# A graph attention kernel: the loads of two weight matrices and the order of the first linear products

### What does this kernel compute?

```python
h = jnp.maximum(_layernorm(x, axis=-1), 0.0)
for l in range(2):
    m_left = einsum('bsh,oh->bso', h, W_left[l])
    m_right = einsum('bsh,oh->bso', h, W_right[l])
    u_left = einsum('bih,bjh->bij', h, m_left) / sqrt(H)
    u_right = einsum('bih,bjh->bij', h, m_right) / sqrt(H)
    u = u_left * triu(adj, 0) + u_right * swapaxes(triu(adj, 1), 1, 2)
    e = exp(u) * adj
    attention = e / (sum(e, axis=2, keepdims=True) + 1e-10)
    ctx = matmul(attention, einsum('bsh,oh->bso', h, W_lin[l]) + b_lin[l])
    h = relu(_layer_norm(ctx, ln_a[l], ln_b[l]))
out = x + h
```

### What does the change do?

SyncE no longer issues block 0 of layer 0's W_lin; ScalarE does, after its first activation (`touch_root`) has ended. W_left of layer 1 is issued ahead of the second group's adjacency and three row vectors. On TensorE, three of the warm products between the first two turns and the linear products go, the order within `first_linears` changes, and the turn of graph 3 comes one product earlier within `linear(0, 2)`. On VectorE the low half of block 0 is made before the low half of graph 0, and the high half of block 2 is made here and not on ScalarE; its low half goes from VectorE to GpSimd.

```diff
 load_x0(0)
 load_x0(1)
-load_lin0(0)
 load_lin0(1)
 load_x0(2)
...
     sp.dma_start(b_col[:, :], ln_b[0].rearrange("(c p) -> p c", p=128)).then_inc(vec_loaded, 16)
+for c in range(CH):
+    sp.wait_ge(lin0_lo[c], 1)
+load_raw(RAWS)
 load_adj(1)
 sp.dma_start(bias_row[:, 1], b_lin[1:2, :].to_broadcast([128, H])).then_inc(row_loaded, 16)
 sp.dma_start(a_row[:, :], ln_a[1:2, :].to_broadcast([128, H])).then_inc(row_loaded, 16)
 sp.dma_start(b_row[:, :], ln_b[1:2, :].to_broadcast([128, H])).then_inc(row_loaded, 16)
-for n in range(RAWS, len(WEIGHTS)):
-    if n == RAWS:
-        for c in range(CH):
-            sp.wait_ge(lin0_lo[c], 1)
-    else:
-        sp.wait_ge(weight_lo[n - RAWS], 1)
+for n in range(RAWS + 1, len(WEIGHTS)):
+    sp.wait_ge(weight_lo[n - RAWS], 1)
     load_raw(n)
...
 # TensorE, linear()
 for hs, ws in PASSES:
-    if i == 2 * CH and turn_within is not None:
-        x_turn(*turn_within)
...
     for c in range(CH):
+        if i == 2 * CH - 1 and turn_within is not None:
+            x_turn(*turn_within)
...
 # TensorE, first_linears()
 product(0, HI, HI, 0, start=True)
+pe.wait_ge(lin0_lo[0], 1)
+product(0, HI, LO, 0)
+wait_hT(0, HI, 1)
+product(1, HI, HI, 0, start=True)
+product(1, HI, LO, 0)
 wait_hT(0, LO, 0)
 product(0, LO, HI, 0)
-wait_hT(0, HI, 1)
-product(1, HI, HI, 0, start=True)
-pe.wait_ge(lin0_lo[0], 1)
-for b in range(2):
-    product(b, HI, LO, 0)
...
 # TensorE
 x_turn(0, 0)
-warm(2)
 x_turn(0, 1)
-warm(1)
 first_linears()
...
 # ScalarE
 touch_root()
+act.wait_ge(root_set, 1)
+act.dma_start(w_raw[:, 0, 0], W_lin_turned[0][0:128, :]).then_inc(lin0_loaded[0], 16)
...
 first_linear_weight(1)
 x_square_root(0, 2, 3)
-first_linear_weight(2)
 x_turn(0, 2)
...
 # VectorE
 first_linear_high(0)
+first_linear_weight(0)
 x_turn(0, 0)
-first_linear_weight(0)
 x_turn(0, 1)
 x_statistics(0, 2)
 x_moment(0, 2)
+first_linear_high(2)
 x_reciprocal(0, 2, 3, 3)
 x_normalise(2)
-first_linear_weight(2)
...
 # GpSimd
 first_linear_weight(1)
+first_linear_weight(2)
```

### What did one profiled run look like?

How to read it: one execution, slowest core, us unless ns; L and a number is a source line. 1 busy time by engine, 2 the same in 40 slices (tenths; PEclk the granted TensorE clock), 3 DMA queues, 4 the chain that set the end, 5 groups by cost and what they waited for, 6 DMA issues and landing times.

```text
span 122.6 us, 1900 instructions; the slowest of 8 cores (121.8 to 122.6 us)
## 1 busy us (share of the span) xinstructions
PE 114.0 (93%) x682; PEld 103.0 (84%) x682; DVE 93.7 (76%) x224; ACT 62.5 (51%) x131; POOL 9.5 (8%) x27
## 2 busy tenths in 40 slices
PE   6799999999997999999999999999999999999910
PEld 6688888788985888999988888999999999999700
DVE  0787589989447798876699989654968989688881
ACT  4144656686083834865444647637465314641640
POOL 6030000000000003000000030000002200020070
PEclk9999999999999999999999999999999999999996
DMA  3999986467940000000000000000000030300033
GB/s 98 187 271 273 253 221 147 88 102 162 296 176 5 5 0 0 0 0 0 0 5 0 0 0 0 0 0 5 0 0 3 0 128 5 128 0 0 7 122 128
DMA packets 8184, 8.63 MB, mean 70 GB/s; under 512 B 1264, under 2 KB 8176, under 8 KB 8176
## 3 DMA queue, kind: packets, MB, share of 16 engines
q1 hardware_dynamic: 8032, 8.33, 25.8%
q10 hardware_dynamic: 144, 0.20, 0.4%
HBM read 6.95 MB, written 1.57 MB: 70 GB/s over the span
## 4 chain that ended last, share of the span: by engine, by line
PE 84%; DVE 6%; DMA 3%; ACT 2%; issue 2%; POOL 1%; SPq 0%
PE bank L366 41%; PE bank L410 17%; PE bank L455 13%; PE bank L514 6%; DMA x_in<-in_x_dram 3%; PE bank L316 2%; PE bank L333 2%; PE bank L418 1%; DVE x_bn L831 1%; DVE hT L858 1%; ACT e_full L666 1%; DVE bank L1009 1%; DVE u_sum L915 0%; DVE em_full L922 0%; DVE z L1020 0%
## 5 line engine op out<-in xcount | busy, mean ns | idle before, releaser
L366 PE MATMUL bank<-hT,w 128*128 128x512 f32 (+1 forms) x270 | 53.6, 351 | 0.0
L366 PEld LDWEIGHTS bank<-hT,w 128*128 128x128 f32 x270 | 43.2, 188 | 6.3
L410 PE MATMUL bank<-w,hT 128*128 128x384 f32 x126 | 24.5, 341 | 0.0
L633 ACT ACTIVATE nT<-bank 128x512 fp32r<-128x512 f32 (+1 forms) x30 | 15.1, 510 | 13.6 <-PE bank L366 13.6
L410 PEld LDWEIGHTS bank<-w,hT 128*128 128x128 f32 x126 | 21.3, 188 | 0.5 <-ACT hT L596 0.5
L872 DVE TENSOR_TENSOR nT<-bank,nT 128x512 fp32r<-128x512 f32 (+1 forms) x30 | 17.1, 577 | 2.6 <-ACT nT L633 2.1
L455 PE MATMUL bank<-nT,hT 128*128 128x256 f32 x144 | 18.8, 284 | 0.0
L455 PEld LDWEIGHTS bank<-nT,hT 128*128 128x128 f32 x144 | 18.1, 191 | 0.4 <-DVE nT L872 0.2
L639 ACT ACTIVATE h_lin<-lin_full 128x384 fp32r<-128x384 f32 x15 | 7.8, 525 | 8.4 <-DVE lin_full L878 8.2
L514 PE MATMUL bank<-h_lin,expT 128*128 128x386 f32 (+1 forms) x48 | 10.3, 346 | 0.9 <-issue 0.7
L514 PEld LDWEIGHTS bank<-h_lin,expT 128*128 128x128 f32 x48 | 8.3, 188 | 2.2 <-issue 1.6
(11 more groups left out here) (85 smaller groups left out, 119.8 us busy)
## 6 DMA issues: line engine op xcount, KB each, us to landing
x_in<-in_x_dram SPq DMA_DIRECT2D x8, 192.0 KB, 7.8
w_raw<-in_L_gnn_W_left_dram SPq DMA_DIRECT2D x2, 576.0 KB, 10.5
w_raw<-in_L_gnn_W_right_dram SPq DMA_DIRECT2D x2, 576.0 KB, 12.3
out_dram<-z SPq DMA_DIRECT2D x3, 384.0 KB, 2.5
w_raw<-_L_gnn_W_lin_turned_dram SPq DMA_DIRECT2D x3, 192.0 KB, 4.8
w_raw<-_L_gnn_W_lin_turned_dram SPq DMA_DIRECT2D x1, 576.0 KB, 13.9
adjT<-in_adj_turned_dram SPq DMA_DIRECT2D x2, 256.0 KB, 6.4
adj_in<-in_adj_dram SPq DMA_DIRECT2D x2, 256.0 KB, 8.5
```

The costliest lines, as they stand in the source:

```text
L366: mm = pe.matmul(project_bank(k, first, end), w[ws][:, layer, m, o, c * 128:(c + 1) * 128], hT[g][hs][:, o, first * S:end * S], start=(i = ...
L410: mm = pe.matmul(linear_bank(t, b)[:, 0:H], hT[g][hs][:, c, b * S:(b + 1) * S], w[ws][:, layer, LIN, c, :], start=(i == 0 and not own_bias ...
L633: act.activation(nT[HI][:, c, first:end, m, :], project_bank(k, first, end).rearrange("p (b i) -> p b i", i=S), ACT.Copy).then_inc(project ...
```

### What were the times without the change?

| | before |
|---|---|
| time, median of 3 runs | 123.94 us (lowest 123.81) |
| profiled execution: its own time | 124.3 us |
| profiled execution: span of the slowest core | 122.6 us |
| TensorE busy | 114.0 us (93%) |
| VectorE busy | 93.7 us (76%) |
| ScalarE busy | 62.5 us (51%) |
| GpSimd busy | 9.5 us (8%) |
| mean granted TensorE clock, that core | 0.990 |

### What was expected?

TensorE was taken to bound the stretch the change touches; 0.7 us at the start plus 0.66 us at the later gap made 1.36 us, from 123.94 to 122.6 us, range 121.8 to 123.8.

### What happened to the run time?

The edit cost 2.7% of the run time.

The changed kernel takes 127.59 us against 123.95 us before (medians of 6 runs each). The ratio is 1.0266, with an interval of [1.0229, 1.0304]: slower by 3.3 us by the ratio and by 3.6 us by the two medians, where 1.3 us faster was forecast. Disturbed runs, slower on one die or far above the rest (of before the one at 132.6 us, of after the one at 127.65 us, of the kernel with the load put back the one at 145.23 us), are left out of the ratios.

A forecast was written before the change was run, and what follows sets the result against it.

The forecast's parts named there:

- The start: TensorE between first linear product and first projection: 1.4 us of gaps, half of them won by the change, 0.7 us.
- the strongest way to a slower time: W_lin's first block, issued later on a second queue, lands at 8 us; 125.1 us; slower was given chance 0.02.
- The price of the late load: At VectorE's cast of W_lin's first block: cast 1.8 us late, so 123.94 + 1.8 - 0.66 = 125.1 us.
- the later gap: TensorE's loss at 38.33 us, before the first context products: 0.66 us, gone once W_left of layer 1 lands earlier.
- The gain of the new order: At the start: block 0's low half first, GpSimd makes block 2's, batch 3's chain about 0.5 us forward; 0.7 us won.
- Three warm products as filler: On TensorE at the start: the three warm groups cut are filler; no time was put on them.

### Why was the prediction wrong?

**The main cause.** The kernel became slower because block 0 of W_lin, which ScalarE now issues at 2.34 us behind four loads of 192 KB, lands at 8.0 to 8.7 us on the eight cores; VectorE casts it at 8.74 us on the slowest core and not near 6.2 us, and TensorE stands 2.3 us. With that load put back in third place on SyncE's queue, and all else of the change kept, the kernel took 124.21 us (1.0007 of before); with the load alone moved it took 126.97 us (1.0239). The difference of the first to the change, 1.0266 - 1.0007, is 3.2 us: 2.1 us stay when products on zeros fill the gap and keep the clock up (126.31 us, 1.0177), and 1.1 us are the clock, which fell to 1.2 GHz.

**The start was to gain 0.7 us.** This was the step that failed. The forecast counted 1.4 us of gaps on TensorE between the first linear product and the first projection, put half of them as won, and took it for granted that block 0 would still be there when VectorE came to it. In its place the first projection started 4.1 us later on the slowest core (19.61 us and not 15.47 us). The late landing was told as the strongest way to a slower time, with nearly the right landing time (8 us). But it was left out of the sum and of the range, whose upper end of 123.8 us lies below the 125.1 us worked out for it, and all that is slower by over 2% was given a chance of 0.02. Two things that were to be had from the profile of before spoke for it. The issue rows put a landing at 7.2 us (4.8 us after an issue near 2.4 us), and that is 1 us past the need. And the cast of block 0 was already waiting on other cores than the one that was read. In the kernel before, the timeline of core 4 has

```profile
6.67 0.36 DVE L819 CAST w<-w_raw 128x384 fp32r<-128x384 f32 x1 [0.76 <-DMA w_raw<-_L_gnn_W_lin_turned_dram]
```

so the load had no slack where it was. Cores 1 and 5 waited too, 0.34 and 0.77 us.

**The price of the late load.** The prediction put it at 1.8 us for the wait alone, and at 125.1 us in all, with the 0.66 us of the later gap taken off. With the clock kept up the late load cost 2.1 us, so the wait was nearly right. What was left out is the clock, 1.1 us, and no gain of 0.66 us was there to be taken off. On the slowest core 14 products took 5.12 us, and 3.40 us in the kernel before. Core 7 of the same run kept 2.4 GHz after as long a gap, so the fall isn't certain on a core, but with eight cores one that falls sets the time.

**The gain of the new order, by itself.** It was put at half of the 1.4 us of gaps. With the load put back, the gain of all the rest together was nothing that can be measured (ratio 1.0007, interval [0.9986, 1.0029]). Giving block 2's low half to GpSimd was counted as 0.5 us off VectorE. It does leave VectorE, but block 2's cast came to VectorE in exchange (0.46 us), and GpSimd's 1.00 us subtraction then runs beside VectorE's normalisation of graph 2, which takes 1.12 us and not 0.48 us, and ends about 0.2 us after GpSimd does. So VectorE was rid of 0.55 us and took on 0.46 us and 0.64 us, and the turn of graph 2 came later (10.75 us at the median core, and 10.55 us before). With GpSimd held back until that normalisation had ended, the kernel took 123.81 us (0.9969), 0.4 us less than the 124.21 us with the load put back alone. The late load met the same overlap: a cast of block 0 that began beside GpSimd's subtraction took up to 1.15 us, and one alone 0.35 us. The lengthened casts ended about 0.2 us after GpSimd did, whether they had begun 0.3 or 0.9 us before its end. The Trainium skill has the mechanism (SBUF — State Buffer, "Who interferes with whom"): VectorE and GpSimd share a pair of SBUF ports as an exclusive lock, and tensor_scalar and cast can need it. The traces agree for both instructions.

**The later gap was to give 0.66 us.** This was TensorE's gap ahead of the first context products, which the earlier load of layer 1's W_left was to close. It was read on one core only. In the profiled run of before, core 3 loses 0.66 us ahead of its first context products, because W_left of layer 1 landed late (ScalarE waited 3.55 us for it); on the other seven cores the first context follows the projections with no gap, though ScalarE waits there too on five of them, 0.81 to 2.23 us. After the change the gap is gone on all cores. But the next slowest core of that run is only 0.4 us shorter (122.2 against 122.6 us), so no more than 0.4 of the 0.66 us were to be had even there; and that run took 124.3 us, where the median was 123.94 us: the earlier load evens out one slow core. No run had this part alone, so its worth by itself wasn't measured.

**Three warm products as filler.** The three products on zeros that were cut were said to be filler only. With them cut and the load put back, the clock stayed at 2.4 GHz (on the slowest core up to 50 us, on all eight up to 20 us), so while the load is in time this holds. With the load late it isn't shown: with the load alone moved, and the old order and all warm products in place, the clock fell on one core of eight, and in the whole change on seven.

### What carries over to other kernels?

While the first transfers are under way, a load's landing depends on when it is issued and on what is ahead of it and beside it. Another engine is no way past the line: issuing one load from another engine after a wait of its own moved it back and slowed the loads beside it, and moving it forward delayed another. Before moving a load, read on every core how long its first reader already waits: a reader that waits on three of eight cores has no slack, and the slowest core sets the time. Before work goes from VectorE to GpSimd, look at what VectorE runs beside it, and see whether it is a tensor_scalar or a cast.

### What did the runs show of the hardware?

- After a gap of 2.28 us on TensorE the granted clock fell from 2.4 to 1.2 GHz on core 5, and after one of 2.35 us it didn't on core 7 of the same run. It fell after a gap of 1.74 us on core 1 when ScalarE issued the load first, and in that run after 1.25 us on core 2 but not after 1.26 us on core 5. With the load alone moved it fell on core 3 after a gap of 1.02 us and held on cores 0 and 7 after 2.06 us. So the length of the gap alone doesn't tell.
- A 128x384 fp32 tensor_scalar on VectorE took 1.12 us beside a GpSimd tensor_tensor of 1.00 us, and 0.48 us alone; bn_stats took 0.55 us either way. A 128x384 cast took 0.35 us alone and up to 1.15 us when it began beside GpSimd. Where the cast had begun first (core 2 of the changed kernel, 8.21 us against 8.22 us), it took 0.36 us and GpSimd's subtraction 1.20 us in place of 1.00 us.
- A 192 KB load issued at 2.34 us by ScalarE landed 6.4 us later on the slowest core (5.7 to 6.4 us on the eight), and one issued at 2.65 us by SyncE on its own queue 5.4 us later (4.4 to 5.4 us). With ScalarE's load beside it, x of graph 2 on SyncE's queue landed 5.9 to 6.5 us after its issue, and 4.4 to 5.4 us with all loads on SyncE's queue.
